# Scores of a graph attention layer: a linear column term and a relu in two halves, instead of one float32 product

## What was changed

It uses leaky(u) = 0.2 u + 0.8 relu(u). The linear part of the row's own term is the same for every edge of a row and drops out of the softmax, so that only the column's part stays: a projection `hw` gives 8 more columns of the node product (264 instead of 256), split into `hi` and `lo`, copied by GpSimd into `put_b` and multiplied with SJ. The relu is split: ScalarE writes its high half `rh`, VectorE the remainder `rl`, and both meet `put_w`, which holds the high part of the weights in columns 0 to 63 and the low part in columns 64 to 127. The two halves of the scores' rows are added afterwards (ScalarE copies one, VectorE adds the other). The marks of row ends, formerly made by `put_m` and a subtraction for each group of eight, are made for all graphs in `prepare` by one-hot products of the two digits of the row end's place, written to DRAM at layer 1's start, and read back for each group.

```diff
@@ layer0
-                            m = pe.transpose(bW[:, P * k:P * k + P], raw[:, k, :], ident[:, :])
+                            pe.transpose(bW[:, P * k:P * k + P], raw[:, k, :], ident[:, :])
+                        m = pe.matmul(bW[:, 2 * P:2 * P + HEADS], raw[:, 0, :], hw[:, :], start=True, stop=True)
...
@@ prepare
+                pe.wait_ge(hot_ok, 2)
+                for g in range(B):
+                    half, col = g // HALF_B, LOW * (g % HALF_B)
+                    d = pe.matmul(e.wide[2 * half * LOW:2 * half * LOW + ECAP // LOW, col:col + LOW], hotA[:, g, :],
+                                  hotB[:, g, :], start=True, stop=True)
+                d.then_inc(spot_mm, 1)
...
+                q.add(v.tensor_copy(parts[:, 0, :], e.close[:, :]))
+                q.wait()
+                q.add(v.tensor_scalar(parts[:, 1, :], parts[:, 0, :], 5, None, ALU.logical_shift_right))
+                q.add(v.tensor_scalar(parts[:, 2, :], parts[:, 0, :], LOW - 1, None, ALU.bitwise_and))
+                q.wait()
+                q.add(v.tensor_scalar(digits[:, :, :], parts[:, 1:3, :], 1.0, None, ALU.add))
+                q.wait()
+                for hot, k, count in ((hotA, 0, ECAP // LOW), (hotB, 1, LOW)):
+                    v.tensor_tensor(hot[:, :, :], e.number1[:, 0:count].unsqueeze(1).broadcast_to([P, B, count]),
+                                    digits[:, k, :].unsqueeze(2).broadcast_to([P, B, count]), ALU.is_equal).then_inc(hot_ok, 1)
...
@@ layer1_packed, SyncE
+                        for r in range(R):
+                            sp.dma_start(mark[HEADS * r:HEADS * (r + 1), 0:ECAP],
+                                         e.mark_v[R * (K - 1) + r, :].partition_broadcast(HEADS)).then_inc(mark_in, 16)
...
@@ layer1_packed, GpSimd
+                    pool.wait_ge(s.lo_ok, n + 1)
+                    if n >= R:
+                        pool.wait_ge(e_mm, 3 * (n - R) + 3)
+                    k = HEADS * (n % R)
+                    pool.tensor_copy(put_b[:, n % R, k:k + HEADS], s.hi[:, 2 * P:].bitcast(F32)).then_inc(put_ok, 1)
+                    pool.tensor_copy(put_b[:, n % R, H + k:H + k + HEADS], s.lo[:, 2 * P:].bitcast(F32)).then_inc(put_ok, 1)
...
@@ layer1_packed, TensorE
-                        pe.matmul(out, e.put_w[:, pos, :], vv[:, (pos + k) % 2, 0:width(k)], start=False,
+                        pe.matmul(out, e.put_w[:, pos, :], rh[:, (pos + k) % 2, 0:width(k)], start=False, stop=False)
+                        pe.matmul(out, e.put_w[:, pos, :], rl[:, (pos + k) % 2, 0:width(k)], start=False,
                                   stop=(pos == R - 1)).then_inc(e_mm, 1)
...
-                            pe.matmul(bE[:, chunk(k)], e.put_m[:, pos, :], s.SI[:, pos % 4, chunk(k)], start=(pos == 0), stop=False)
+                            pe.matmul(bE[:, chunk(k)], put_b[:, pos, :], s.SJ[:, pos % s.slots, chunk(k)],
+                                      start=(pos == 0), stop=False)
...
-                        pe.matmul(pair_bank(pos, 1)[:, 0:2 * P], s.xT[:, :], e.WlrT[:, :, :], start=True, stop=True).then_inc(s.p_mm, 1)
+                        pe.matmul(pair_bank(pos, 1)[:, 0:2 * P + HEADS], s.xT[:, :], e.Wlr[:, :], start=True, stop=True).then_inc(s.p_mm, 1)
...
@@ layer1_packed, ScalarE
+                for k in range(2):
+                    act.activation(spots[:, k, :, :], e.wide[2 * k * LOW:2 * k * LOW + ECAP // LOW, 0:HALF_B * LOW].rearrange(
+                        "a (g b) -> a g b", b=LOW), ACT.Copy, scale=-MARK).then_inc(spots_ok, 1)
...
-                        act.mul(vv[:, (pos + k) % 2, 0:width(k)], pair_bank(pos, k)[:, 0:width(k)], SLOPE).then_inc(t_ok, 1)
+                        act.activation(rh[:, (pos + k) % 2, 0:width(k)], pair_bank(pos, k)[:, 0:width(k)],
+                                       ACT.Relu).then_inc(t_ok, 1)
...
-                            act.wait_ge(z_ok, K - 1)
-                        act.copy(es[:, :], bE[:, 0:ECAP]).then_inc(es_ok, 1)
+                            act.wait_ge(at_mm, 2 * K - 2)
+                        act.copy(top[:, :], bE[H:2 * H, 0:ECAP]).then_inc(low_ok, 1)
...
@@ layer1_packed, VectorE
-                        v.tensor_tensor(vv[:, b, 0:w], bU[b][:, 0:w], vv[:, b, 0:w], ALU.max).then_inc(v_ok, 1)
+                        v.scalar_tensor_tensor(rl[:, b, 0:w], bU[b][:, 0:w], 0.0, rh[:, b, 0:w].bitcast(F32),
+                                               ALU.max, ALU.subtract).then_inc(v_ok, 1)
...
+                        v.wait_ge(low_ok, K)
+                        v.tensor_tensor(es[:, :], bE[0:H, 0:ECAP], top[:, :], ALU.add).then_inc(es_ok, 1)
...
-                        z.add(v.tensor_tensor(mark[:, 1:ECAP], es[H:2 * H, 1:ECAP], es[H:2 * H, 0:ECAP - 1], ALU.subtract))
```

More of the change, by code:

```diff
@@ L29 @@
 MARK = 2.0 ** 100
+LOW = 32
+HALF_B = B // 2
 LOWEST = -1e35
@@ L89, in sb @@
             return c.enter_context(nc.sbuf_tensor("a_" + name, shape, dt))
+        e.spent = []
         def sem(name):
-            return c.enter_context(nc.semaphore("a_" + name))
+            e.spent.append(c.enter_context(nc.semaphore("a_" + name)))
+            return e.spent[-1]
         cur, ident = e.cur, e.ident
@@ L111, in layer0 @@
         rmean = sb("rmean", [P, 4])
-        mk = sb("mk", [P, 1])
+        ws = sb("ws", [P, HEADS])
+        hw = sb("hw", [P, HEADS])
+        whi = sb("whi", [P, HEADS], F32R)
+        wlo = sb("wlo", [P, HEADS], F32R)
         bic = sb("bic", [P, P])
@@ L124, in layer0 @@
             "late_in", "flat_ok", "turn_mm", "turn_ok", "seq_w", "mean_ok", "rows_ok", "seq_p"))
+        hw_ok = sem("hw_ok")
         bX, bT, bV, bS, bP, bO, bD, bW = e.banks
@@ L158, in _ @@
                 pool.memset(e.ones[:, :], 1.0).then_inc(flat_ok, 1)
-                pool.memset(e.put_w[:, :, :], 0.0).then_inc(flat_ok, 1)
-                pool.memset(e.put_m[:, :, :].bitcast(F32), 0.0).then_inc(flat_ok, 1)
+                pool.memset(e.put_w[:, :, :].bitcast(F32), 0.0).then_inc(flat_ok, 1)
                 pool.memset(e.b2x[:, :], 0.0).then_inc(flat_ok, 1)
@@ L165, in _ @@
                           allow_small_or_imprecise_dtypes=True).then_inc(flat_ok, 1)
[L166 to L169, removed]
+                pool.wait_ge(flat_ok, 6)
                 q.add(pool.affine_select(out=e.hsel[:, :], in_=e.hsel[:, :], compare_op=ALU.is_ge, fill=0.0,
@@ L177, in _ @@
                 H = 8 * HEADS
+                pool.tensor_scalar(hw[:, :], e.hsel[:, :], e.wcol[:, 0:1], SLOPE, ALU.mult, ALU.mult).then_inc(hw_ok, 1)
+                q.add(pool.tensor_scalar(ws[:, :], e.hsel[:, :], e.wcol[:, 0:1], 1.0 - SLOPE, ALU.mult, ALU.mult))
+                q.wait()
+                q.add(pool.tensor_copy(whi[:, :], ws[:, :]))
+                q.wait()
+                q.add(pool.tensor_tensor(wlo[:, :], ws[:, :], whi[:, :].bitcast(F32), ALU.subtract))
+                q.wait()
                 for k in range(8):
[L179 to L182, removed]
+                    q.add(pool.tensor_copy(e.put_w[:, k, HEADS * k:HEADS * (k + 1)], whi[:, :].bitcast(F32)))
+                    q.add(pool.tensor_copy(e.put_w[:, k, H + HEADS * k:H + HEADS * (k + 1)], wlo[:, :].bitcast(F32)))
                 for k, row, wide_row in ((0, e.b2c, e.b2x), (1, bic, e.b3x)):
@@ L256, in _ @@
                         pe.wait_ge(late_in, NL)
+                        pe.wait_ge(hw_ok, 1)
                         for k in range(2):
-                            m = pe.transpose(bW[:, P * k:P * k + P], raw[:, k, :], ident[:, :])
+                            pe.transpose(bW[:, P * k:P * k + P], raw[:, k, :], ident[:, :])
+                        m = pe.matmul(bW[:, 2 * P:2 * P + HEADS], raw[:, 0, :], hw[:, :], start=True, stop=True)
                         m.then_inc(turn_mm, 1)
@@ L297, in _ @@
                         act.wait_ge(turn_mm, 1)
-                        act.copy(e.WlrT[:, :, :], bW[:, 0:2 * P].rearrange("p (a f) -> p a f", a=2)).then_inc(turn_ok, 1)
+                        act.copy(e.Wlr[:, :], bW[:, 0:2 * P + HEADS]).then_inc(turn_ok, 1)
             @block.vector
@@ L363, in prepare @@
         worst = c.enter_context(nc.sbuf_tensor("p_worst", [P, 2], F32))
-        mask_ok, sum_mm, seq = sem("mask_ok"), sem("sum_mm"), sem("seq")
+        mask_ok, sum_mm, seq, hot_ok, spot_mm = (sem(k) for k in ("mask_ok", "sum_mm", "seq", "hot_ok", "spot_mm"))
+        parts = c.enter_context(nc.sbuf_tensor("p_parts", [P, 3, B], I32))
+        digits = c.enter_context(nc.sbuf_tensor("p_digits", [P, 2, B], F32))
+        hotA = c.enter_context(nc.sbuf_tensor("p_hotA", [P, B, ECAP // LOW], BF16))
+        hotB = c.enter_context(nc.sbuf_tensor("p_hotB", [P, B, LOW], BF16))
         bank = e.banks[0]
@@ L373, in _ @@
                                    base=0, pattern=[[1, P]], channel_multiplier=-1).then_inc(mask_ok, 1)
+                for spent in e.spent:
+                    pool.sem_clear(spent)
             @block.tensor
@@ L393, in _ @@
                 q.wait()
```

(92 more changed lines are left out.)

## The program it belongs to

```python
g_l = (h @ W_l.T).reshape(b, n, H, F)          # H = 8 heads, F = 16
g_r = (h @ W_r.T).reshape(b, n, H, F)
g_sum = g_r[:, :, None, :, :] + g_l[:, None, :, :, :]
e = jnp.einsum('bijhf,f->bijh', jax.nn.leaky_relu(g_sum, 0.2), w_attn)
e = jnp.where(mask == 0, -jnp.inf, e)
a = jax.nn.softmax(e, axis=2)
attn_res = jnp.einsum('bijh,bjhf->bihf', a, g_r)
out = jax.nn.leaky_relu(attn_res.reshape(b, n, H * F), 0.2)
```

## The kernel as it stood

| what | value |
|---|---|
| measured time, median of 3 | 1443.3 us |
| profiled execution, span | 1440.6 us |
| TensorE (PE) busy | 1335.4 us, 93% |
| VectorE (DVE) busy | 1150.7 us, 80% |
| ScalarE (ACT) busy | 923.1 us, 64% |
| GpSimd (POOL) busy | 321.7 us, 22% |
| 310 to 960 us: PE, DVE, ACT busy | 620.4, 505.6, 347.4 of 650 us |
| same stretch: granted TensorE clock, DMA share | 0.98, 0.83 |

### Its profile

The page is one execution under the profiler, slowest core; times in us unless marked ns, Lnnn a source line. Parts: engine busy times, 40 slices in busy tenths (PEclk is TensorE's granted clock), DMA queues, the critical chain, the costliest instruction groups (busy, mean ns, idle before and its releaser), DMA issues. The chain is left out here.

```text
span 1440.6 us, 29223 instructions
## 1 busy us (share of the span) xinstructions
PE 1335.4 (93%) x9775; PEld 1117.2 (78%) x9834; DVE 1150.7 (80%) x2223; ACT 923.1 (64%) x2474; POOL 321.7 (22%) x579
## 2 busy tenths in 40 slices
PE   7984999999999999999999975999999999999867
PEld 6873666888888888888888874888888888888766
DVE  5875788787888878788787644698989898999967
ACT  5763666555555555555655212788888888888745
POOL 2012443233222232222322000000100010001176
PEclk9997999999999999999999998999999999999979
DMA  5302768988888888888888774987888788877244
GB/s 148 90 23 87 275 259 308 340 315 304 322 323 313 322 299 325 320 311 322 299 325 317 263 256 168 364 285 268 272 276 275 269 273 276 277 267 269 88 118 118
DMA packets 137592, 371.92 MB, mean 258 GB/s; under 512 B 12896, under 2 KB 71904, under 8 KB 137440
## 3 DMA queue, kind: packets, MB, share of 16 engines
q1 hardware_dynamic: 137440, 370.00, 72.6%
HBM read 233.64 MB, written 136.31 MB: 257 GB/s over the span
## 5 line engine op out<-in xcount | busy, mean ns | idle before, releaser
L1159 PE MATMUL wide<-W2c,c_h 128*128 128x128 f32 x1280 | 174.4, 275 | 3.1 <-issue 0.2
L749 PE MATMUL wide<-b_vv,put_w 128*128 128x512 f32 (+1 forms) x384 | 170.4, 525 | 4.2 <-DVE b_vv L928 4.0
L1159 PEld LDWEIGHTS wide<-W2c,c_h 128*128 128x128 f32 x1280 | 170.9, 194 | 3.4
L771 PE MATMUL bank<-b_wt,b_SITl 128*128 128x136 f32 x1280 | 160.1, 280 | 11.3 <-DVE b_wt L979 11.3
L771 PEld LDWEIGHTS bank<-b_wt,b_SITl 128*128 128x128 f32 x1280 | 156.4, 190 | 17.8 <-DVE b_wt L979 13.7
L979 DVE TENSOR_TENSOR b_wt<-bank,b_aT 128x512 f32<-128x512 f32 (+1 forms) x192 | 103.7, 596 | 77.7 <-PE bank L796 77.4
L928 DVE TENSOR_TENSOR b_vv<-duo,b_vv 128x512 f32<-128x512 f32 (+1 forms) x192 | 109.4, 597 | 55.1 <-ACT b_vv L851 54.3
L1289 DVE TENSOR_REDUCE c_var<-c_ysq 128x4 f32<-128x512 f32 (+1 forms) x192 | 113.4, 591 | 46.7 <-ACT c_ysq L1218 46.6
L1130 POOL TENSOR_SCALAR c_bb<-bet,deg 128x128 f32<-128x128 f32 x64 | 50.5, 806 | 416.9 <-DVE c_res L1349 416.9
L851 ACT ACTIVATE b_vv<-duo 128x512 f32<-128x512 f32 (+1 forms) x192 | 101.1, 526 | 48.2 <-PE duo L509 48.1
L1211 ACT ACTIVATE c_h<-bank,b1c 128x512 f32<-128x512 f32 (+1 forms) x192 | 118.8, 619 | 14.2 <-PE bank L1149 11.0
(11 more groups left out here) (227 smaller groups left out, 3309.9 us busy)
## 6 DMA issues: line engine op xcount, KB each, us to landing
si_d<-b_SI SPq DMA_DIRECT2D x64, 640.0 KB, 3.0
sj_d<-b_SJ SPq DMA_DIRECT2D x64, 640.0 KB, 4.1
sit_d<-b_SIT SPq DMA_DIRECT2D x64, 640.0 KB, 5.3
b_SJl<-sj_d SPq DMA_DIRECT2D x64, 640.0 KB, 5.8
b_SITl<-sit_d SPq DMA_DIRECT2D x64, 640.0 KB, 6.0
c_SJ<-sj_d SPq DMA_DIRECT2D x64, 640.0 KB, 5.1
c_SI<-si_d SPq DMA_DIRECT2D x64, 640.0 KB, 6.5
c_SIT<-sit_d SPq DMA_DIRECT2D x64, 640.0 KB, 4.0
```

The source lines that it names most:

```text
L749: pe.matmul(out, e.put_w[:, pos, :], vv[:, (pos + k) % 2, 0:width(k)], start=False, stop=(pos == R - 1)).then_inc(e_mm, 1)
L771: d = pe.matmul(ring[1][:, 0:W], SITl[:, ob, j, :], wt[:, ob, j, :], start=(j == 0), stop=(j == TILES - 1))
L1159: d = pe.matmul(bY[k][:, a:a + P], h[:, k, a:a + P], e.W2c[:, :], start=False, stop=(j == last))
```

## Forecast, written ahead of the run

TensorE, busy 620 of 650 us, was taken to set layer 1's steady step, with two stretches paced by VectorE. The sum was 1443 - 18 (layer 1's steps) + 12 (preparation and layer 1's start) = 1437 us, range 1425 to 1449.

## Timing with the edit

Change in run time: -1.5%.

The kernel takes 1420.8 us (median of 4 runs, 1418.7 to 1423.6) against 1443.7 us in the same comparison: 22.9 us less, ratio 0.9849 with a 95% interval of 0.9824 to 0.9873. The sign was forecast, the size was not: 1437 us, with a range down to 1425.

What follows compares the result with a forecast made beforehand.

Steps and rivals of the forecast that it cites:

- VectorE works without a pause from the third maximum to the next graph's first product: Layer 1's steps: VectorE alone paces 512.05 to 514.56, so shorter second and third score products only turn into waiting.
- The finishing step, one in four, gains nothing, as VectorE goes straight from the finishing operation to the third maximum: Layer 1, the one step in four that finishes a group: VectorE was taken to set the pace, gain zero.
- The first score product's 0.36 to 0.40 us is on the path in the other steps: Layer 1, three steady steps in four: only this product lies ahead of VectorE's stretch; 0.4 x 3/4 x 50 = 15 us.
- The third piece's product lies behind the path: Layer 1's steps: the shorter third score product lies in VectorE's stretch and turns into waiting, no gain.
- Layer 1's steps were put at -18 us: Layer 1's step loop: a gain of 15 us in 50 steady steps and about 3 us in the first 14.
- the 3 us for the first 14 steps: Layer 1's first 14 steps, ahead of the steady ones: a gain of about 3 us in all.
- The preparation and layer 1's start cost 12 us: Added in series: compares 5.2 us, small operations 1.5, 64 small products 4.5, layer 1's start perhaps 1; 12 us.
- The one-hot compares: Preparation: VectorE's compares of 4608 elements, at 1.54 us for 1280, were to take about 5.2 us.
- The small operations ahead of them: Preparation, ahead of the one-hot compares: small operations were to take 1.5 us.
- The 64 one-hot products: Preparation, behind the one-hot compares: 64 small products were to take about 4.5 us.

## Review

### Why the prediction was right in sign and wrong in size

**The main cause.** The kernel got 22.9 us faster (ratio 0.9849) because two waits of layer 1's 63 steps for TensorE became shorter. The steps lost 24.8 us between the two profiled executions, a longer preparation took back 8.0 us, and 4.5 us behind layer 1 are not explained. The larger wait is for the first piece's score product, which runs ahead of the gather of the third piece (the products that spread the projections over its edges). The float32 product held TensorE for 0.86 us, and the two products of split halves hold it for 0.47 us: the way from one graph's `lo` (the low half of its projections, on which the gathers wait) to VectorE's operation on the third piece fell from 9.11 to 8.72 us, by 0.39 us. With the products of this piece issued twice the changed kernel took 1441.8 us, 21 us more. The smaller wait is for the second piece's score product, ahead of the next graph's projection, which was 0.16 us late for `lo` before the change. With the products of this piece issued twice a steady step grew by 0.27 us and the kernel took 1434.7 us, 14 us more. 0.39 + 0.16 = 0.55 us is what three steady steps in four lost (11.14 to 10.59).

**VectorE works without a pause from the third maximum to the next graph's first product: wrong.** This step of the prediction wrote off all that the second piece saves. There were two chains into `lo`: VectorE's own (the third maximum, then SJ, the selection by column, then `lo`), and TensorE's projection, ScalarE's copy `hi`, ScalarE's copy of g_r, `lo`. The second ended last, by 0.16 us. No bracket stood at the row of `lo`, but the distances of starts told it: SJ to `lo` took 1.69 us before the change and 1.53 us after it, where the copies were early. In the kernel before, with `lo` freed from the second copy and nothing else, the steady step fell from 11.14 to 10.97 us and the time to 1429.2 us, 12.6 us less. `lo` and the copy read one PSUM bank, and the kernel keeps them apart in time. The Trainium skill, page "PSUM — Partial Sum Buffer", section "PSUM bank collisions raise a hardware error", states that two engines may not access the same bank and quadrant at once, reads included; no run here shows such a collision, as `lo` waits for the copy before and after the change, and in the kernel with `lo` freed the copy reads `hi` in SBUF.

**The finishing step, one in four, gains nothing, as VectorE goes straight from the finishing operation to the third maximum: wrong.** It gained 0.32 us: 0.16 from `lo`'s wait, and 0.15 because VectorE's third maximum had waited for ScalarE's scaled copy (it started 0.76 us after the finishing operation before, 0.61 us after the change). Again a gap without a bracket was read as no gap. With the first piece's products issued twice the finishing step grew by 0.23 us, and a wait of 0.16 us for ScalarE stood at the third piece.

**The first score product's 0.36 to 0.40 us is on the path in the other steps: right.** 0.39 us measured. **The third piece's product lies behind the path: right.** Issued twice, it left the time at 1419.4 us.

**The sum.** Layer 1's steps were put at -18 us (15 for the steady ones, 3 for the first 14) and lost 24.8 us. By 0.50 us in 12 early steps and 0.32 to 0.58 us in the 47 full steady ones they would have lost 30 us; two single steps gave back 5.3 us. So the 3 us for the first 14 steps came out near by luck: 12 of them gained 6.0 us, and the first group's softmax, at nothing in the prediction, lost 2.45 us. In the first group's softmax VectorE now adds the halves behind ScalarE's copy, and TensorE, which has no weighting yet to do in the meantime, waits 3.5 us for it, against 1.9 us for the copy before:

```profile
205.47 1.22 ACT L941 COPY b_top<-wide 64x1280 f32<-64x1280 f32 x1
206.72 1.48 DVE L1021 TENSOR_TENSOR b_es<-wide,b_top 64x1280 f32<-64x1280 f32 x1 [0.56 <-ACT b_top L941]
208.35 0.82 PE L823 MATMUL wide<-b_SJ,b_put_b 128*128 128x512 f32 x3 [3.54 <-DVE b_es L1021]
210.56 1.27 PE L518 MATMUL bank<-b_SI,b_C 128*128 128x512 f32 x3
```

The wait cost more than its length. TensorE's granted clock, 1.00 at 208 to 209 us, stood at 0.50 (1.2 GHz) from 210 to 212 us and at 1.00 (2.4 GHz) again from 213 us, and the three products of the last row took 1.27 us there, against 0.74 us in a steady step. Behind the wait of 1.9 us in the kernel before, the clock stayed at 1.00.

The other single step, with a wait of 3.3 us for a load of g_r and the clock at 1.00 throughout, stands in the profiled execution of the changed kernel alone; the runs with doubled products took 10.6 to 11.1 us for that step.

The forecast missed by 16 us. By the two profiled executions, which differ by 21.1 us, 6.8 us of that are the steps, 3.9 us the preparation and layer 1's start, and 4.5 us the layers behind. With the first two alone the kernel would have come to about 1443.7 - 24.8 + 8.1 = 1427 us, an estimate from these stretches that still lies inside the forecast's range.

**The preparation and layer 1's start cost 12 us: mis-sized.** The preparation measured 8.0 us, and layer 1's start 0.1 us. The one-hot compares took 5.1 us, and 5.2 were forecast; by the rate that the prediction named (1.54 us for 1280 elements) their 4608 elements come to 5.5 us. The small operations ahead of them took about 1.0 us (forecast 1.5). The 64 one-hot products took 2.2 us instead of 4.5, 0.035 us each, and the two copies of the marks at layer 1's start hid behind VectorE's first operations (forecast 1 us):

```profile
123.03 2.83 DVE L429 TENSOR_TENSOR p_hotA<-number,p_digits 128x2560 bf16<-128x2560 f32 x1
125.78 2.28 DVE L429 TENSOR_TENSOR p_hotB<-number,p_digits 128x2048 bf16<-128x2048 f32 x1
128.12 2.21 PE L401 MATMUL wide<-p_hotB,p_hotA 128*40 128x32 bf16 x64 [7.77 <-DVE p_hotB L429]
139.09 2.04 ACT L908 ACTIVATE b_SJl<-wide 40x1024 f32<-40x1024 f32 x2
```

**Not foreseen and left open: 4.5 us behind layer 1.** The code of layers 2 and 3 is the same, yet they took 542.4 us instead of 546.9. Nearly all of it lies ahead of the first finished group of layer 2: from the layer's first operation to the first square of a result 73.9 us instead of 78.1. There the first gather waited 3.0 us for its selection by row (`c_SI`) in the kernel before, where issuing the load of that took 1.62 us instead of 0.43:

```profile
894.07 1.62 SPq L1114 DMA_DIRECT2D c_SI<-si_d  x1
...
902.26 0.77 PE L1146 MATMUL bank<-c_SJ,c_hi 128*128 128x512 f32 x1 [3.01 <-DMA c_SI<-si_d]
```

Another 1.2 us went by between the first gather and the third (5.88 us before, 4.64 after): TensorE's granted clock stood at 0.50 (1.2 GHz) through most of this stretch in the kernel before, up to about 907.6 us, and in the changed one up to about 885.3 us, a little past the middle of it.

All six kernels agree on this. The kernel before and the one with `lo` freed spend 546.9 and 546.5 us on layers 2 and 3, with a slow issue (1.62 and 1.72 us) and a wait (3.0 and 2.3 us); the changed kernel and the three with doubled products spend 542.4 to 542.8 us and show neither there. In the two kernels without the change one packet of 0.02 MB on the queue for instructions falls within 0.5 us of the start of the slow issue, and in none of the other four does one fall into the first 9 us of the layer. Loading of code, which the change moves, is thus a candidate; no run was made that tells it from others, and the cause stays open.

### What to carry to other kernels

Whether an engine sets the pace of a stretch is told by distances of starts: they have to equal the time of the work alone. A missing idle bracket is no proof, as a wait of 0.16 us without one came to 0.16 x 63 = 10 us here. Before work on an engine is written off as off the path, follow every input of the operation that the next step waits for, not only the engine's own chain: `lo` had two, which ended 0.16 us apart. Where two chains are that close, shortening one pays only down to the other, so the gain of a shorter product has to be read from its place in the step, not from its duration.

### What was unexpected of the hardware

GpSimd's copy of 128x8 elements took 1.39 us and the next one 0.38 us, step after step. The long one starts while VectorE makes SI from two inputs in SBUF, and ends as that ends (511.39 + 1.54 = 512.93; 511.59 + 1.39 = 512.98):

```profile
511.39 1.54 DVE L494 SCALAR_TENSOR_TENSOR b_SI<-number,end,b_after 128x1280 fp32r<-128x1280 f32 x1
```

```profile
511.59 1.39 POOL L777 CAST b_put_b<-b_hi 128x8 fp32r<-128x8 f32 x1 [5.63 <-ACT b_grs L976]
512.92 0.38 POOL L778 CAST b_put_b<-b_lo 128x8 fp32r<-128x8 f32 x1
513.61 0.43 POOL L783 TENSOR_TENSOR b_grest<-b_grs,b_grp 128x128 f32<-128x128 f32 x1
```

Before the change it was GpSimd's first subtraction that ran beside SI, for 1.77 us; behind the two copies it takes 0.43 us. The Trainium skill, page "SBUF — State Buffer", section "SBUF: two separate sides", states that VectorE with two SBUF inputs and GpSimd hold a shared port by turns, each for a whole instruction; the trace agrees, with 1.39 us against 0.38. It cost nothing here: the product that needs these copies starts at 516.65, 3.4 us after the second one ends. In the early steps the margin is small, as a copy ends at 161.24 and the product starts at 161.41.
